# An LSTM step whose cell tanh goes through PSUM, with banks and preparation slots rearranged to suit

**Profile.** One profiled execution on the slowest core, in us unless ns is written; L12 is line 12 of the kernel. 1 busy time (PEld: TensorE's weight loads), 2 busy tenths in 40 slices (PEclk: granted clock), 3 DMA queues, 4 the chain that ended last, 5 costly groups with the idle time before them and its releaser, 6 DMA issues.

```text
span 2535.7 us, 168631 instructions
## 1 busy us (share of the span) xinstructions
PE 2354.6 (93%) x78753; PEld 2086.4 (82%) x78753; DVE 1879.4 (74%) x8102; ACT 563.3 (22%) x2178; POOL 36.7 (1%) x20
## 2 busy tenths in 40 slices
PE   4699999999999999999999999999999999999997
PEld 2388888888888888888888888888888888888886
DVE  2167777777777777777777777777777777777776
ACT  3112222222222222222222222222222222222221
POOL 3100000000000000000000000000000000000000
PEclk8899999999999999999999999999999999999999
DMA  9800000000000000000000000000000000000000
GB/s 378 347 9 13 13 6 11 13 13 13 13 12 5 13 13 13 13 13 10 8 13 13 13 13 13 8 10 13 13 13 13 12 6 12 13 13 13 9 8 7
DMA packets 30629, 72.88 MB, mean 29 GB/s; under 512 B 10756, under 2 KB 10976, under 8 KB 28904
## 3 DMA queue, kind: packets, MB, share of 16 engines
q1 hardware_dynamic: 25176, 51.18, 6.1%
q10 hardware_dynamic: 4496, 10.65, 1.1%
q0 software_dynamic: 256, 0.26, 0.0%
HBM read 53.67 MB, written 8.39 MB: 24 GB/s over the span
## 4 chain that ended last, share of the span: by engine, by line
PE 71%; DVE 23%; DMA 3%; issue 2%; SPq 0%; ACT 0%; DVEq 0%
PE ps_rec L518 57%; DVE xw L691 7%; PE ps_turn L442 5%; DVE w_sb L696 5%; PE ps_prep L442 5%; DMA w_sb<-in_L_cond_W_dram 3%; DVE w_sb L703 3%; DVE h_sb L718 3%; DVE gates L708 2%; DVE h_sb L713 2%; PE ps_y L442 2%; DVE h_sb L722 1%; PE ps_ada L442 1%; PE ps_ada L499 1%; PE ps_ada L492 1%
## 5 line engine op out<-in xcount | busy, mean ns | idle before, releaser
L518 PE MATMUL ps_rec<-wh_parts,h_sb 128*32 128x256 bf16 x49152 | 1461.3, 273 | 114.2 <-DVE h_sb L722 109.4
L518 PEld LDWEIGHTS ps_rec<-wh_parts,h_sb 128*32 128x32 bf16 x49152 | 1225.2, 97 | 336.1 <-DVE h_sb L722 278.7
L691 DVE STREAM_TRANSPOSE xw<-ps_rec 128x256 f32<-128x256 f32 x1024 | 469.0, 458 | 306.4 <-PE ps_rec L518 273.1
L358 ACT ACTIVATE gates<-w_sb 128x64 f32<-128x64 f32 x1024 | 263.3, 257 | 1348.5 <-DVE w_sb L696 1289.7
L442 PE MATMUL ps_prep<-pool_region,wx_sb 128*32 128x128 f32 x16384 | 497.1, 273 | 0.6 <-DVE pool_region L677 0.3
L442 PEld LDWEIGHTS ps_prep<-pool_region,wx_sb 128*32 128x32 f32 x16384 | 450.7, 110 | 2.2 <-DVE xw L685 0.9
L696 DVE TENSOR_REDUCE w_sb<-xw 128x64 f32<-128x256 f32 x1024 | 426.9, 417 | 17.6
L361 ACT ACTIVATE w_sb<-gates 128x16 f32<-128x16 f32 x1024 | 221.4, 216 | 515.9 <-DVE gates L708 515.9
L713 DVE SCALAR_TENSOR_TENSOR h_sb<-gates,w_sb 128x16 f32<-128x16 f32 x1024 | 197.9, 193 | 144.4 <-ACT w_sb L361 144.4
L718 DVE TENSOR_TENSOR h_sb<-h_sb 128x16 f32<-128x16 f32 x1024 | 197.1, 193 | 34.9
L722 DVE TENSOR_TENSOR h_sb<-h_sb 128x16 f32<-128x16 f32 x1024 | 190.6, 186 | 17.4
(11 more groups left out here) (90 smaller groups left out, 599.5 us busy)
## 6 DMA issues: line engine op xcount, KB each, us to landing
w_sb<-in_L_cond_W_dram SPq DMA_DIRECT2D x16, 2048.0 KB, 21.6
out_dram<-w_sb SPq DMA_DIRECT2D x256, 32.0 KB, 2.3
x_sb<-in_x_dram SPq DMA_DIRECT2D x248, 32.0 KB, 2.5
xw<-in_L_cond_Wh_dram ACTq DMA_DIRECT2D x4, 1024.0 KB, 11.2
wx_sb<-in_L_cond_Wx_dram ACTq DMA_DIRECT2D x4, 1024.0 KB, 12.2
pool_region<-in_L_cond_W_dram SPq DMA_DIRECT2D x1, 1024.0 KB, 6.8
wx_sb<-in_L_cond_base_up_dram ACTq DMA_DIRECT2D x1, 1024.0 KB, 19.6
down_sb<-in_L_cond_base_down_dram ACTq DMA_DIRECT2D x1, 1024.0 KB, 14.5
```

The source lines that it names most:

```text
L358: nc.scalar.activation(gates[nh][:, 0:GATES * HG], inputs[nh], ACT.Tanh, scale=0.5).then_inc(gates_done[nh], 1)
L518: last = nc_mm(ps_rec[nh][GROUP * j:GROUP * j + GROUP, 0:GATES * HU], h_bits[:, c, :, 1], rhs[:, :, u0:u0 + HU], start=(first and w == 0), ...
L691: nc.vector.transpose(xw[par][:, nh, :, :, s:s + LEAD], ps_rec[nh][:, 0:GATES * HU]).then_inc(turn_done[nh], 1)
```

**Starting point.**

| What | Value |
|---|---|
| median of 3 runs | 2539.84 us |
| the profiled execution | 2537.48 us, its span 2535.7 us |
| PE, VectorE, ScalarE busy | 93%, 74%, 22% of the span |
| chain that ended last | PE 71%, DVE 23%, DMA 3%, issue 2%, ACT 0% |
| L713, h from `tanh_c` (DVE, SBUF, 16 elements) | x1024, 193 ns each, 144.4 us idle before it <- ACT L361, 512 times |
| L361, tanh of the cell (ACT, SBUF, 16 elements) | x1024, 216 ns each, 515.9 us idle before it |
| L358, tanh of the gates (ACT, SBUF, 64 elements) | x1024, 257 ns each |
| L741, y (DVE, SBUF, 32 elements) | x512, 205 ns each |
| L674, u and v (DVE, read from PSUM, 128 elements) | 273 ns each |
| two plain steps, 1241.80 to 1251.09 | 9.29 us |

**Task.**

```python
# x: (8, 512, 512); cond: (8, 512)
c = layernorm(cond) * gamma + beta
a1, b1, a2, b2 = split(gelu(c @ W1 + bias1) @ W2 + bias2)      # each (8, 512, 8)
u   = x . a2;  mid = gelu(x @ base_down + u . b2)
v   = b1 . mid
x1  = x + (x + mid @ base_up.T + a1 . v)
# LSTM over 512 time steps, batch 8, hidden 512
xW = x1 @ Wx + b
for t in range(512):
    a = xW[:, t] + h @ Wh
    i, f, o = sigmoid(a[:, :1536]) in three parts; g = tanh(a[:, 1536:])
    c = f * c + i * g
    h = o * tanh(c)
out = x1 + hs
```

**Change tried.** The tanh of the cell goes to the PSUM bank `ps_turn` instead of SBUF, and VectorE reads it there. To leave that bank to it, x1 is accumulated in the bank of the middle layer (`ps_y`), and u and v in the bank of the flips. Three waits order the users of the shared banks. The table of slots changes: the eighth step has five units instead of seven, steps ten to twelve have eight instead of seven, the last has seven instead of eight.

```diff
-SLOT_SIZES = (6, 6, 6, 6, 8, 8, 8, 7, 7, 7, 7, 7, 7, 7, 7, 8)
+SLOT_SIZES = (6, 6, 6, 6, 8, 8, 8, 5, 7, 8, 8, 8, 7, 7, 7, 7)
...
-        tanh_c = [small[:, 3 * SLOT_W + HG * i:3 * SLOT_W + HG * i + HG] for i in pair]
...
-        rank_x1_banks = ps_ada[0], ps_turn
+        tanh_c = [ps_turn[:, HG * i:HG * i + HG] for i in pair]
+        rank_x1_banks = ps_flip, ps_mid
...
                     elif unit == "v":
                         if i == 0:
                             pe.wait_ge(prep_taken, m16 + TAKEN["mid"])
+                            if m16 > BT:
+                                pe.wait_ge(y_turned, m16 // BT - 1)
...
# flip_x
                 if n > 1:
                     pe.wait_ge(y_turned, n - 2)
+                    pe.wait_ge(prep_taken, (n - 1) * BT + TAKEN["v"])
...
# flip_y
                 pe.wait_ge(x_turned, min(n + 3, NB))
+                if n + 2 < NB:
+                    pe.wait_ge(prep_taken, (n + 2) * BT + TAKEN["u"])
```

**Outcome.** Change in run time: -0.76%.

The changed kernel took 2520.59 us, median of 6 runs (2517.03 to 2525.25), against 2540.82 us (2538.05 to 2545.3, 6 runs) for the kernel before: ratio 0.9924, 95% interval 0.9912 to 0.9935. The prediction's 2522 us lies 1.4 us from it. The profiled span went from 2535.7 to 2515.6 us, at the same granted clock of 0.99.

What follows compares the result with a forecast made beforehand. It took a 4.64 us step as one loop: PE's 96 recurrent matmuls, VectorE's and ScalarE's gate work, then PE again. Terms 12.8 + 6.3 - 1 = 18 us less gave 2522 us, range 2505 to 2542.

Steps and rivals of the forecast that it cites:

- Where it acts: Cell tanh, each step: only the second half's state waits for it, arriving amid PE's matmuls; a quicker first-half tanh buys nothing.
- The bound: PE's recurrent matmuls: the late second half costs at most 0.06 us per step, 31 us in 512 steps.
- The size: Tanh's write and read together bring the second half 0.025 us forward per step, estimated at 12.8 us in all.
- The read: VectorE reading the tanh from PSUM: rows show no dearer read, 128 elements in 273 ns against 32 in 205.
- The table: Step with the flip of x: two matmuls, some 0.44 us, leave it; 0.21 us in 30 blocks, 6.3 us gained.
- The way to slower: VectorE's PSUM read starts later, each step grows 0.03 us, 15.4 us; 2549 us with the table's 6.3; slower 0.10.
- The flip of y: Steps with the flip of y: may cost back 1 us.
- The sum: Whole kernel: 12.8 + 6.3 - 1 = 18 us less.

**Why the prediction was right.**

The kernel went from 2540.82 to 2520.59 us, ratio 0.9924 (0.9912 to 0.9935), where 2522 us was forecast. The main cause is PE's stall in the middle of each step's 96 recurrent matmuls: they wait after 36 of them for the second half of the hidden state, and the tanh of the cell, on the way to that half, takes 187 ns into PSUM where it took 216 ns into SBUF. With the tanh in PSUM and the old table kept the kernel took 2526.8 us, ratio 0.9954; the new table with the tanh in SBUF took 2532.28 us, ratio 0.9975. The first is about two thirds of the gain. With the banks moved, the waits added and the table changed but the tanh in SBUF, a plain step still took 4.64 us, as before, so it is the place of the tanh that shortens it.

- **Where it acts.** The prediction said that the tanh is on the path for the second half only, by way of the stall in the matmuls. The traces show it: that half's last remainder starts 0.76 us into the step instead of 0.79, the stretch from the first recurrent to the first preparation matmul fell from 2.69 to 2.65 us, the weight loads of these 96 matmuls from 2.58 to 2.55 us, and a plain step from 4.64 to 4.61 us. VectorE's time from the sum of the second half to its products stayed 0.74 us (1245.36 to 1246.10 before, 1245.09 to 1245.83 after). The first half's last remainder, which lets the next step begin, comes only behind those products, so the first half's quicker tanh brings nothing. With four matmuls put ahead of the wait, the stall was gone (2.63 us, weight loads 2.52), and the recurrence lasted 2365.6 us with the tanh in PSUM and 2365.8 in SBUF. Another chain, from the end of the first bank, sets the step in these two kernels, so they show that the place of the tanh is worth nothing there, not that the stall is its only way in every kernel.
- **The bound.** It said that at most 0.06 us per step, 31 us, was to be had there, the difference between steps on time (2.69 us) and late ones (2.63). No run passed that bound: 2.65 us with the tanh in PSUM, 2.63 with no stall at all. Putting four matmuls ahead of the wait did not bring the rest of it: the step took 4.62 us, since the first bank was ready 0.08 us later (1.98 us into the step instead of 1.90) and the first half's chain, from that bank on, was then the longer one.
- **The size.** It took 0.025 us per step, 12.8 us in 512 steps, as an estimate without a row for a ScalarE write to PSUM. From the first to the last operation that reads the tanh, the profiled recurrence fell from 2380.5 us (146.5 to 2527.0) to 2367.7 us (148.5 to 2516.2) with the tanh in PSUM and the old table: 12.8 us. The half came 0.03 us sooner, the 29 ns of the tanh, in steps that start on time; the step behind the flip of x, which starts late, took 4.59 us in both kernels (1223.28 to 1227.87, and 1220.33 to 1224.92). The bounds of the estimate were read from rows, its place between them was not, so the agreement to a tenth of a microsecond is luck.
- **The read.** It argued from rows in which VectorE reads PSUM at no visible price (128 elements in 273 ns against 32 in 205). These are different operations of different sizes and can't single out the read; the runs did. The read took 185 ns where it had taken 193, and the next operation still starts 0.22 us after it (1241.86 to 1242.08, before 1242.14 to 1242.36). The way to slower, a read that starts later, did not come: VectorE starts 0.03 us after the tanh's end in both kernels.
- **The table.** It counted 0.21 us for the flip of x in 30 blocks, 6.3 us. (It called what the table moves out of that step two matmuls; they are two units of four, and 0.44 us is right for the two units.) The step with the flip and the next took 9.49 us before and 9.21 after; the table, with the banks and waits and the tanh in SBUF, measured 0.25% (0.16 to 0.34), 6 us, and 5.4 us in its profiled recurrence. The steps that went from seven units to eight kept the pace of the others, 4.61 us, since PE idled 0.26 us in steps of seven and four matmuls of a unit take 0.22 us.
- **The flip of y.** It allowed 1 us. The step with that flip and the next take 9.24 us (1255.40 to 1264.64) against 9.22 for two plain ones, 0.6 us in 31 blocks.
- **The sum.** It came to 18 us. The two profiled recurrences differ by 19.0 us (2380.5 and 2361.5), and the profile after began its recurrence 1.6 us sooner (144.9 us against 146.5), which no term of the sum had; the medians differ by 20.2 us.

On the tanh's write the Trainium skill ("ScalarE: Activation LUTs", Step-by-step: what each stage is for) says that PSUM is ScalarE's lower-latency port; this trace agrees with 187 ns against 216. The Trainium skill ("Perfetto Trace Analysis", Optimizing Scalar/DVE Operations) states an access overhead of about 93 ns for ScalarE on SBUF and 51 on PSUM, 60 ns for VectorE on SBUF and 125 on PSUM; by those figures the pair would have lost about 23 ns, an estimate from that page, and some 12 us over 512 steps. The runs differ: ScalarE, whose output moved, gained 29 ns, and VectorE, one of whose two inputs moved, lost nothing that a row shows, so the measurement decides.

**What to carry to other kernels.**

For a small result that ScalarE hands to VectorE on the path, PSUM can be the better place, if a bank can be freed for it. Look for what the engine in front waits for in the middle of its work, not only at its start: here 0.03 us of a wait after 36 of 96 matmuls was worth 0.5%, while the same tanh's other half was worth nothing. Compare steps that start late with steps on time: the difference bounds what shortening such a wait can give, and moving work ahead of the wait can expose the next chain at once, as it did here: the stall was gone, and the recurrence took 4 us longer than in the changed kernel.

**What the runs showed of the hardware.**

A tanh of 16 elements per partition took 187 ns into PSUM and 216 ns into SBUF, and VectorE's operation with one input from PSUM and one from SBUF took 185 ns against 193 with both from SBUF. The start-up ahead of the recurrence differed from trace to trace, from 144.4 to 148.7 us in the kernels shown above, more than some of the effects asked about; comparing the recurrence alone took that out.
